# Leaf masks from the first step of the last group in a tree-routed feed-forward kernel

## The edit

`MASKED` now holds every step of group 3, so its first four steps are masked steps with a mask load of their own. In group 2 the stages for group 3 follow the table `EARLY`, in which the routing ends three steps sooner (`select` at 16 instead of 19). GpSimd casts group 3's leaves after its subtraction of step 16 instead of after the last one. ScalarE makes four relus in place for group 3 within group 2's last steps. TensorE waits for `leaf_sel` at the bias matmul.

```diff
+EARLY = dict(LATER, turn=0, wspec=2, prod2=(3, 4), agg=5, scale=6, outproj=7, residual=8, mean1=8, rstd1=9,
+             norm1=10, xturn=11, split=12, route=13, decide=14, path=15, select=16)
+AT = (FIRST, dict(LATER, scores=19), EARLY, LAST)
...
-            if s >= (PAIRS if g == 0 else HALF_TREE):
+            if s >= (PAIRS, HALF_TREE, HALF_TREE, 0)[g]:
...
                 store_leaves(g)
+                if MASKED[g, 0] is not None:
+                    load_masks(g, 0, 0)
                 if g > 0:
                     load_masks(g, 0, 1)
...
                     if MASKED[g, s] is not None and not is_last(g, s):
                         subtract_high(g, s)
-                if g + 1 < GROUPS:
+                    if g == 2 and s == AT[g]["select"]:
+                        take_leaves(3)
+                if g < 2:
                     take_leaves(g + 1)
...
                         pe.wait_ge(mlp_done, TREES * g + 1)
+                    if tree == 0:
+                        pe.wait_ge(leaf_sel_done, g + 1)
...
                     if s + AHEAD < STEPS:
                         relu_full(g, s + AHEAD)
+                    if j is not None and s in (STEPS - AHEAD, STEPS - AHEAD + 1):
+                        relu_full(j, s + AHEAD - STEPS)
                 take_output(g, 2)
                 if j is not None:
                     relu_hi(j, AHEAD - 2)
                     take_turned_v(g)
+                    relu_full(j, AHEAD - 2)
                     relu_hi(j, AHEAD - 1)
                     take_probs(g)
+                    relu_full(j, AHEAD - 1)
```

More of the change, by code:

```diff
@@ L51 @@
 LAST = dict(LATER, scores=17, smax=19)
-AT = (FIRST, dict(LATER, scores=19), LATER, LAST)
+EARLY = dict(LATER, turn=0, wspec=2, prod2=(3, 4), agg=5, scale=6, outproj=7, residual=8, mean1=8, rstd1=9,
+             norm1=10, xturn=11, split=12, route=13, decide=14, path=15, select=16)
+AT = (FIRST, dict(LATER, scores=19), EARLY, LAST)
 AHEAD = 4
```

## The program it belongs to

```python
x = x + cross_attention(layernorm(x), ctx)      # autocorrelation by Fourier transform, top 9 lags
def _fff(x, node_w, node_b, w1, b1, w2, b2):
    ...
    sel = one_hot(leaf, 16)
    hidden_all = relu(einsum('nd,ldh->lnh', xf, w1) + b1[:, None, :])
    hidden = hidden_all * sel.T[:, :, None]
    return einsum('lnh,lho->no', hidden, w2) + sel @ b2
q, k, v = _fff(xn, q...), _fff(xn, k...), _fff(xn, v...)   # xn = layernorm(x)
x = x + softmax(q @ k.T / sqrt(128)) @ v
```

## The kernel as it stood

| | before |
|---|---|
| median of the timed runs | 226.79 us |
| the profiled execution's own time | 226.48 us |
| its span | 224.7 us |
| PE busy | 213.8 us, 95% of the span |
| DVE / ACT / POOL busy | 157.6 / 141.5 / 135.5 us |
| TensorE's share of the chain that ended last | 73% |
| ACT L881, relu in place, mean of 74 | 618 ns |
| PE L660, leaf-selection matmul, xcount | 20 |
| PE L681, mean busy of one | 427 ns |

### Its profile

The page is one execution under the profiler, slowest core; times in us unless marked ns, Lnnn a source line. Parts: engine busy times, 40 slices in busy tenths (PEclk is TensorE's granted clock), DMA queues, the critical chain, the costliest instruction groups (busy, mean ns, idle before and its releaser), DMA issues.

```text
span 224.7 us, 3535 instructions
## 1 busy us (share of the span) xinstructions
PE 213.8 (95%) x1109; PEld 174.9 (78%) x1113; DVE 157.6 (70%) x380; ACT 141.5 (63%) x291; POOL 135.5 (60%) x129
## 2 busy tenths in 40 slices
PE   7998888999999899999999999999999999999993
PEld 6897785887888667778888787878876878888872
DVE  2678876796669994776599878685796536655463
ACT  3347663764835576586455798375659675888851
POOL 4283809587644567965644776098449721989820
PEclk9999999999999999999999999999999999999999
DMA  6999000039200000873400000973100029530001
GB/s 197 328 281 355 19 0 3 18 84 197 75 23 1 0 0 20 169 153 98 98 0 0 0 4 22 231 178 67 38 0 0 0 76 216 150 95 0 1 3 47
DMA packets 19171, 18.24 MB, mean 81 GB/s; under 512 B 1360, under 2 KB 18032, under 8 KB 19152
## 3 DMA queue, kind: packets, MB, share of 16 engines
q1 hardware_dynamic: 18960, 17.83, 32.1%
q10 hardware_dynamic: 192, 0.18, 0.3%
HBM read 16.56 MB, written 1.44 MB: 80 GB/s over the span
## 4 chain that ended last, share of the span: by engine, by line
PE 73%; ACT 10%; DVE 9%; POOL 3%; issue 2%; DMA 1%; DVEq 0%; another core or an unknown queue 0%; POOLq 0%
PE hid_ps L651 8%; PE hid_ps L653 8%; PE hid_ps L652 8%; PE mlp_ps L681 8%; PE mlp_ps L689 8%; PE mlp_ps L682 7%; POOL masked_lo L476 3%; ACT masked_hi L875 3%; PE mlp_ps L526 2%; DVE gated L1176 2%; PE turn_ps L569 2%; PE turn_ps L568 2%; PE hid_ps L660 2%; ACT w_raw L897 2%; PE turn_ps L594 2%
## 5 line engine op out<-in xcount | busy, mean ns | idle before, releaser
L476 POOL TENSOR_TENSOR masked_lo<-gated,masked_hi 128x512 fp32r<-128x512 f32 x74 | 94.7, 1295 | 56.8 <-ACT gated L881 55.8
L1176 DVE SCALAR_TENSOR_TENSOR gated<-hid_ps,b_col,w_raw 128x512 f32<-128x512 f32 x76 | 56.0, 747 | 29.1 <-PE hid_ps L653 22.2
L875 ACT ACTIVATE masked_hi<-gated 128x512 fp32r<-128x512 f32 x76 | 47.8, 629 | 45.2 <-DVE gated L1176 44.9
L881 ACT ACTIVATE gated<-gated 128x512 f32<-128x512 f32 x74 | 45.7, 618 | 0.0
L681 PE MATMUL mlp_ps<-masked_hi,w_hi 128*128 128x512 f32 x96 | 41.0, 427 | 0.0
L651 PE MATMUL hid_ps<-x_hi,w_hi 128*128 128x512 f32 x96 | 38.8, 405 | 0.0
L689 PE MATMUL mlp_ps<-masked_lo,w_hi 128*128 128x512 f32 x96 | 38.1, 396 | 0.0
L652 PE MATMUL hid_ps<-x_lo,w_hi 128*128 128x512 f32 x96 | 37.9, 395 | 0.0
L682 PE MATMUL mlp_ps<-masked_hi,w_lo 128*128 128x512 f32 x96 | 37.9, 395 | 0.0
L653 PE MATMUL hid_ps<-x_hi,w_lo 128*128 128x512 f32 x96 | 37.9, 395 | 0.0
L1187 DVE SCALAR_TENSOR_TENSOR masked_lo<-hid_ps,masked_hi 128x512 fp32r<-128x512 f32 x20 | 13.7, 687 | 11.3 <-ACT masked_hi L875 11.0
(11 more groups left out here) (158 smaller groups left out, 326.8 us busy)
## 6 DMA issues: line engine op xcount, KB each, us to landing
w_raw<-leaf_rows_dram SPq DMA_DIRECT2D x38, 256.0 KB, 4.6
w_raw<-w_dram SPq DMA_DIRECT2D x6, 512.0 KB, 8.4
ctx_sb<-ctx_dram SPq DMA_DIRECT2D x4, 256.0 KB, 6.8
out_dram<-x_all SPq DMA_DIRECT2D x3, 256.0 KB, 2.3
x_all<-x_dram SPq DMA_DIRECT2D x2, 256.0 KB, 4.7
x_all<-x_dram SPq DMA_DIRECT2D x1, 512.0 KB, 9.8
sel_raw<-sel_rows_dram SPq DMA_DIRECT2D x1, 432.0 KB, 10.0
leaf_rows_dram<-sel_raw SPq DMA_DIRECT2D x4, 96.0 KB, 1.7
```

The lines of the kernel that those rows point to most:

```text
L476: nc.gpsimd.tensor_tensor(masked_lo[:, s % BUFFERS], gated[n % GATED_BUFFERS][:], masked_hi[:, s % BUFFERS].bitcast(F32), ALU.subtract).th ...
L875: nc.scalar.activation(masked_hi[:, s % BUFFERS], source, ACT.Relu).then_inc(masked_hi_done, 1)
L881: nc.scalar.activation(buf, buf, ACT.Relu).then_inc(gated_relu_done, 1)
L1176: nc.vector.scalar_tensor_tensor(gated[n % GATED_BUFFERS][:], hid_ps[s % HID_BANKS][:], b1_col[:, s:s + 1], masks[load % MASK_BUFFERS][:, ...
```

## Timing with the edit

New time over old: 1.0045, so close to no change.

| | before | after |
|---|---|---|
| median of 18 runs each | 226.70 us | 227.75 us |
| ratio, 95% interval | | 1.0045 (1.0034 to 1.0057) |
| the profiled execution's span | 224.7 us | 225.9 us |
| PE busy | 213.8 us | 212.2 us |
| TensorE's share of the chain | 73% | 63% |

The change makes the kernel 0.45% slower, about 1.0 us. TensorE is busy for 1.6 us less and the chain of work that ended last leaves it more often. In the chain VectorE has 12% (9% before) and DMA 4% (1% before).

A forecast was written before the change was run, and what follows sets the result against it. TensorE was taken to set the pace, six matmuls or about 1.4 us a masked step, GpSimd's subtraction nearly as long. Sum: 226.8 + 0.6 (group 2's end) + 0.3 (normalisation) = 227.7 us, range 226.0 to 229.0.

The forecast's parts named there:

- larger term, at group 2's end: TensorE's wait for ScalarE's copy before the turning of v: copy 0.8 us later, fourth removed matmul returns 0.23: net +0.6 us.
- smaller term, for the moved stages: Normalisation: TensorE waits 1.3 us at the transposes, against 1.0 us lost before; net +0.3 us, stages behind not squeezed.
- the four matmuls: Leaf-selection matmuls removed from group 3's first steps: 0.235 us each, 0.94 us in all; three vanish in the wait before v.
- the wait for the normalisation: VectorE needs 7.5 us from project_out to normalisations' end; transposes four steps behind, about 5.8 us, so TensorE waits 1.3 us.
- GpSimd's stop: GpSimd stops for the leaf cast with six group 2 subtractions outstanding, hardly catches up; lag adds over 1 us, about 229 us.

## Afterwards

### Why the prediction was right in its sum, and where a term was wrong

The forecast was 227.7 us, no change by the half-per-cent bound with a lean to slower; 227.75 us was measured, against 226.70 us before. The sum held, and so did the mechanism of its larger term, at group 2's end. The smaller term, for the moved stages, had a wrong step in it, and terms left out made up for that by luck.

**The main cause, as forecast.** The forecast let the copy of group 2's last output on ScalarE come 0.8 us later, since group 3's masked steps put VectorE's gating and a second relu ahead of it, and reckoned net +0.6 us with the four matmuls left out. The four matmuls were worth 0.23 us each (two together gave 0.46 us in the trace), but ScalarE, which takes its work in order, has the first two masked steps of group 3 ahead of that copy, and TensorE's wait for it grew from 0.24 us to 1.80 us. The growth of 1.56 us has three parts, told behind the rows. Here is step 1 of group 3 in the changed kernel, from its last hidden matmul to its high part on ScalarE:

```profile
180.62 0.40 PE L661 MATMUL hid_ps<-x_hi,w_lo 128*128 128x512 f32 x1
...
181.06 0.75 DVE L1190 SCALAR_TENSOR_TENSOR gated<-hid_ps,b_col,w_raw 128x512 f32<-128x512 f32 x1 [0.30 <-PE hid_ps L661]
...
181.85 0.62 ACT L885 ACTIVATE masked_hi<-gated 128x512 fp32r<-128x512 f32 x1
```

And in the kernel before, where ScalarE takes the high part from PSUM itself:

```profile
180.53 0.39 PE L660 MATMUL hid_ps<-leaf_sel,sel_w 128*128 128x512 f32 x1
...
180.96 0.60 ACT L875 ACTIVATE masked_hi<-hid_ps 128x512 fp32r<-128x512 f32 x1 [1.03 <-PE hid_ps L660]
```

The high part, and the exponentials behind it, start 1.23 us after that matmul's start in place of 0.43 us: 0.80 us for the gating between them. The second relu of step 1, between the exponentials and the copy, takes 0.51 us more, and TensorE arrives 0.23 us earlier because step 2 has a matmul less. The second relu of step 0 also stands ahead, but cost nothing here: it ran from 181.33 to 181.85, and the gating of step 1 ended only at 181.81.

The copy came 1.43 us later than in the old trace, of which 0.17 us is the start of the execution and 0.38 us was already lost before it, so 0.88 us where 0.8 us was forecast. The step-by-step comparison gives +1.09 - 0.46 = +0.63 us for this place with all four matmuls counted, where +0.6 us was forecast. With the second relu of step 1 moved behind the copy, the kernel took 1.0018 of the old time in place of 1.0045; with both relus of that step moved there, 0.9995. The old kernel with one more activation at that place, on data that nothing reads, took 1.0022. The masked first steps are thus the cause, by what stands ahead of the copy in ScalarE's order and not by the amount of work.

The timed runs put even more on this part. With the stages moved and the four steps left plain, the kernel took 1.0001 of the old time, so the masks make 1.0045 - 1.0001, about 1.0 us (the two intervals allow some 0.7 to 1.3 us), and the stages next to nothing. The traces say 0.63 and 0.38 us. The total is sure; how it splits between the two is open by some 0.3 us.

**Why all of it reaches the end.** From group 3's step 0 to its step 23 the distance between the two traces is constant (+1.01 and +1.02 us). TensorE is the engine that sets the pace there, so a microsecond lost once is never recovered, whatever the others have in hand.

**The step that failed: the wait for the normalisation.** The forecast let TensorE wait 1.3 us at the transposes of the normalised rows, since the table puts them a step earlier and VectorE would need its old 7.5 us, against 1.0 us lost in this stretch before: net +0.3 us. (By its own figures, 7.5 us of VectorE against 5.8 us of matmuls, the wait would even be 1.7 us.) The stretch won 0.69 us. VectorE's time from the end of the attention's output projection (`project_out`) to the end of the normalisations was not fixed. After the change it was 6.5 us (157.0 to 163.5), because the four normalising operations took 2.08 us and no longer 3.07. Here is VectorE and then GpSimd in the changed kernel:

```profile
161.38 2.08 DVE L1044 TENSOR_SCALAR x_norm<-x_all,mean_var,rstd 128x128 f32<-128x128 f32 x4
...
162.03 2.59 POOL L482 TENSOR_TENSOR masked_lo<-gated,masked_hi 128x512 fp32r<-128x512 f32 x2 [2.49 <-ACT gated L891]
```

And GpSimd in the kernel before, whose four normalising operations ran from 163.70 to 166.77:

```profile
163.87 2.56 POOL L476 TENSOR_TENSOR masked_lo<-gated,masked_hi 128x512 fp32r<-128x512 f32 x2 [2.01 <-ACT gated L881]
```

One such operation takes 0.34 us alone and up to 1.33 us in these traces, which is the length of one subtraction on GpSimd. Before, the two subtractions began 0.17 us after the first normalising operation and held up two of the others; after, GpSimd began 0.65 us after the first and held up one. The Trainium skill, "SBUF — State Buffer", section "Who interferes with whom", says that a tensor_scalar operation in a two-port mode and a GpSimd operation exclude each other for a whole instruction; the durations in both traces agree (0.34 against 1.33 us), though no run here shows the mode itself. So which phase the two engines meet in was worth 1 us of VectorE's time. TensorE's longest wait at the transposes was 0.34 us, until 163.51, and with it they took 1.00 us (2.40 us from one leaf output to the next, of which a bare step is 1.40), before 0.92 us. The three routing matmuls behind them took 0.70 us and met no wait; in the kernel before they took 1.47 us, with a wait of 0.34 us for ScalarE's high part of the turned rows and pauses between them. That is 0.77 us won against 0.08 us lost.

**The terms left out.** The turning of the lag weights moved to group 2's first step. ScalarE copies them behind the first relu of step 4, and that one waited until 145.06 for a gating that waited for group 2's own masks (VectorE idle 1.88 us for the DMA until 144.28). TensorE waited 0.51 us for the copy, 0.63 us with what goes with it. The forecast had no term for this stretch. The leaf cast, set ahead of GpSimd's subtraction of step 17, made GpSimd stand 1.86 us for the leaves and took 0.61 us itself. It held the gating of step 20 back (VectorE idle 2.12 us for GpSimd until 173.71), and through it the copy of the middle tree's output on ScalarE (175.03, before 173.14), and so the attention scores: 0.44 us. The rows of GpSimd and VectorE:

```profile
171.65 0.61 POOL L453 CAST sel_raw<-leaf_sel 96x512 bf16<-96x512 f32 x1 [1.86 <-DVE leaf_sel L1180]
...
173.71 0.75 DVE L1190 SCALAR_TENSOR_TENSOR gated<-hid_ps,b_col,w_raw 128x512 f32<-128x512 f32 x1 [2.12 <-POOL masked_lo L482]
```

The forecast had named GpSimd's stop as the way to 229 us; it was paid for once, at the scores, and did not build up. With the 0.69 us won these terms sum to +0.63 - 0.69 + 0.44 = +0.38 us, near the forecast +0.3 us only by chance, and the first of them is not a fixed price. In the four traces with the same moved stages the loss up to step 4 was 0.64, 0.61, 0.52 and 0.37 us, in the order in which VectorE stood for the DMA of the masks (1.88, 1.83, 1.74 and 1.58 us), and the sum up to step 19 was 0.38, 0.35, 0.26 and 0.11 us. With the stages alone moved, the kernel took 226.49 us beside 226.48 us for the old one. That the cast made the 0.44 us, and the wait for the masks the 0.63 us, is read from the traces and was not tried by a run of its own.

### What to carry to other kernels

Where TensorE sets the pace, a removed matmul is worth its issue interval, and only if nothing else holds the next product: before adding work on another engine, look at which of its results TensorE waits for next and put the new work behind it in that engine's order. A wait of 0.2 us in the trace marked such a place here: one activation set ahead of the awaited copy cost 0.5 us. An operation hidden behind a longer wait, as the second relu of step 0, cost nothing. When stages are moved, look on every engine in the order of its queue for the operation just ahead of the moved one, and at what that one waits for.

### What the runs showed of the hardware

An operation of four elements per partition can take nearly a microsecond. The scaling of the softmax maximum on VectorE took 0.17 us in three of the four groups before (0.94 us in the fourth), and 0.96 us at group 2's end in the changed kernel, while GpSimd subtracted:

```profile
179.15 0.96 DVE L1216 TENSOR_SCALAR s_bias<-s_max 128x4 f32<-128x4 f32 x1
180.02 0.74 DVE L1190 SCALAR_TENSOR_TENSOR gated<-hid_ps,b_col,w_raw 128x512 f32<-128x512 f32 x1
```

It ended when a subtraction did (a row of four, 176.27 to 181.33, so 1.27 us each), and the gating of group 3's step 0 behind it began only then. This cost TensorE nothing here, as VectorE still stood 0.30 us for TensorE ahead of the gating of step 1. The gating itself, which reads one operand from PSUM and the mask from SBUF, kept 725 to 753 ns in all of its 76 places before, with GpSimd at work beside most of them.
